# A transformer block with modulation on one core: the MLP's last on-chip buffers, 864 bytes further up

## The chip, the core and the metric

One core of a Trainium2 chip runs the kernel, in one launch. The metric is device time in microseconds (us); lower is better. Where a run has several executions, the median counts.

## The reference

The input is x, 32 sequences of 128 tokens with 576 features (float32), and one conditioning row per sequence. The block is attention and an MLP, each normalised, modulated and gated:

```python
mod = silu(c) @ ada_w.T + ada_b
shift_msa, scale_msa, gate_msa, shift_mlp, scale_mlp, gate_mlp = split(mod, 6)
h = modulate(rmsnorm(x, g1, D), scale_msa, shift_msa)
qkv = h @ qkv_w.T + qkv_b            # 16 heads of 36, q and k normalised
o = softmax(q @ k.T) @ v
x = x + tanh(gate_msa) * (o @ proj_w.T + proj_b)
h2 = modulate(rmsnorm(x, g2, D), scale_mlp, shift_mlp)
m = gelu(h2 @ fc1_w.T + fc1_b) @ fc2_w.T + fc2_b      # 576 -> 2304 -> 576
x = x + tanh(gate_mlp) * m
```

## The kernel before

**Precision.** Each float32 operand of a large product is split into a high and a low part (`..._hi`, `..._lo`), and a product is the sum of three matmuls: hi by hi, hi by lo, lo by hi. ScalarE (ACT) makes the high part, VectorE (DVE) subtracts for the low one.

**Three stages in a row.** TensorE (PE) works through attention sequence by sequence (to about 0.83 ms), then fc1 and the gelu (to about 1.318 ms), then fc2 (to the end).

**fc1** (`fc1_tile`, lines 1537 to 1568; the matmul is line 1567) walks over blocks of sequences: `BLOCKS` has two blocks of 2 sequences, then seven of 4. For each block it makes 9 steps of two 128-feature tiles, and each tile is 14 matmuls into one PSUM bank. The stationary operand (the "weights" of a matmul, loaded by an LDWEIGHTS just before it) is a 128x128 piece of fc1's weights, `w1_hi`, `w1_lo` or `w1_x`. The moving operand is a row of activations: 256 columns in blocks 0 and 1, 512 in blocks 2 to 8. Block 0's activations lie in `h2_hi` and `h2_lo`; block 1 and later ones in two buffers in turn, `hb_hi_1`/`hb_lo_1` and `hb_hi_0`/`hb_lo_0`. Block 0 starts while attention's last sequence is still being finished. ACT applies the gelu (line 1589), DVE makes sums (lines 1599 to 1602), and SyncE stores them in DRAM.

**fc2** (`tensor`, `pair`, line 1780) takes pairs of sequences, 16 in all. It uses a 2x2 matrix scheme with 7 products in place of 8. For one pair, PE goes through 9 K tiles, and in each through 7 products of 3 matmuls: 21 matmuls of 288 columns, 189 a pair, 3024 in all (the last 36 are in `last_tiles`, line 1739). Here the stationary operand is the activation, `a_hi` or `a_lo`, and the moving one is fc2's weight, `w2_hi` or `w2_lo` of the K tile. All nine K tiles of w2 stay on chip. The activations are loaded again from DRAM (line 1623) into six buffers in turn (`a_slot`: tile k of pair p uses buffer (9p + k) mod 6), split by ACT into three `a_hi` buffers in turn (k mod 3, line 1832), and by DVE in place into `a_lo` (line 1916). Since 9 is odd, even pairs use other `a_lo` buffers for a K tile than odd pairs.

**Addresses.** `Places` (from line 97) lays out the MLP's part of SBUF by hand, one region behind the other: fc1's weights, w2's tiles 0 and 1 (`w2_front`), the gelu buffers `g`, `x`, `tail`, a `small` region, then `w2_back` (tile 2 of w2) and the two activation regions `h(1)` and `h(0)`. In fc2 these regions are used a second time: w2's tile 3 and `a_hi_1` lie in `h(1)`; `a_lo_4`, `a_hi_2`, `a_lo_5` and the result buffers `c`, `p1`, `u2`, `u3`, `u4` in `h(0)`. `Places.base` is byte 48,288 of a partition, counted with the reserved area and constants in front. Each region's size is a multiple of 256 bytes up to `small`, so everything ahead of it has the remainder 160 when its address is divided by 256, but for `w2_hi`, whose start lies 8,064 bytes behind `w2_lo` and has 32. The products' slices of w2 start 1,152 bytes apart, so they move between these two remainders; slices of `a` and of w1 are 512 bytes apart and keep theirs.

```python
def small(self):
    return self.tail() + self.C

def w2_back(self):
    return self.small() + 160
```

Of the kernel before, what the change touches and what calls it, by code (L numbers as in the profile page):

```python
# [102 lines left out]
class Places:  # L103
# [29 lines left out]
        return self.tail() + self.C  # L133

    def w2_back(self):
        return self.small() + 160

    def h(self, i):
        return self.w2_back() + self.W2 + (1 - i) * self.H
# [1934 lines left out]
```

## Time and profile before

| what | value |
|---|---|
| median of 3 runs | 1734.61 us (1730.53 to 1741.16) |
| the profiled execution's own time | 1734.3 us |
| its span, first to last instruction | 1732.5 us |
| granted TensorE clock, mean | 0.994 |
| PE busy | 98% of the span |
| VectorE, ScalarE, GpSimd busy | 66%, 55%, 29% |

The span is read from the profile, 1.8 us below the execution's own time. PE's busy share counts matmuls whose ends overlap, so 98% says only that matmuls follow each other without a gap; what one costs is read from the distance between the starts of two that follow each other, or from a piece of the chain of waits divided by its count.

### The profile page before, as it was taken

What the parts mean: (1) busy time and instruction counts of PE and PEld (TensorE: products, weight loads), DVE (VectorE), ACT (ScalarE), POOL (GpSimd) and SP (SyncE); (2) the same over time, 40 slices, a digit from 0 to 9 for tenths busy, and PEclk for the clock granted to TensorE, in tenths of its full rate; (3) what the DMA queues carried; (4) which work ended last, traced back from release to release, by engine and by line L of the source; (5) the groups of instructions that cost most, each with busy time, mean ns of one, the idle gap of its engine ahead of it and who ended that gap; (6) DMA issues with size and microseconds to landing.
All of it is one profiled execution on the core that took longest, in us unless ns stands there. A gap on an engine that the chain in (4) does not pass through costs nothing.

```text
span 1732.5 us, 35575 instructions
## 1 busy us (share of the span) xinstructions
PE 1697.6 (98%) x11672; PEld 1540.6 (89%) x11672; DVE 1139.4 (66%) x2724; ACT 957.7 (55%) x2165; POOL 504.8 (29%) x740
## 2 busy tenths in 40 slices
PE   6999999999999999999999999999999999999998
PEld 3799999999999999998998888888888999999998
DVE  4788888888888888887633433432336666766676
ACT  4777777777777777776754434443434333333332
POOL 1355555565555555554011111111000000000000
PEclk8999999999999999999999999999999999999999
DMA  9501111111011111023546676666356676666665
GB/s 257 159 29 55 37 45 54 54 54 54 33 49 54 54 54 48 34 70 110 183 167 225 219 241 229 231 224 230 132 186 205 206 221 202 208 218 205 200 217 178
DMA packets 111443, 244.04 MB, mean 141 GB/s; under 512 B 12160, under 2 KB 27276, under 8 KB 111376
## 3 DMA queue, kind: packets, MB, share of 16 engines
q1 hardware_dynamic: 111376, 243.17, 43.7%
q8 instruction: 39, 0.64, 0.1%
q14 instruction: 28, 0.23, 0.0%
HBM read 157.97 MB, written 85.16 MB: 140 GB/s over the span
## 4 chain that ended last, share of the span: by engine, by line
PE 94%; DVE 2%; DMA 1%; ACT 1%; SPq 1%; issue 1%; DVEq 0%; ACTq 0%
PE acc L1567 27%; PE acc L1780 22%; PE q_ps L661 20%; PE y_ps L722 7%; PE pt_ps L691 3%; PE ts_ps L681 3%; PE ts_ps L673 2%; PE tk_ps L673 2%; PE o_ps L697 1%; PE y_ps L599 1%; PE y_ps L641 1%; PE y_ps L709 1%; PE acc L1718 1%; PE o_ps L699 1%; DMA ada<-ada_b_dram 1%
## 5 line engine op out<-in xcount | busy, mean ns | idle before, releaser
L1303 POOL TENSOR_TENSOR rpow<-ssg,minus_half 128x8 f32<-128x8 f32 x128 | 221.9, 1734 | 320.6 <-DVE ssg L1200 320.6
L1780 PE MATMUL acc<-w_hi,a_hi 128*128 128x288 f32 x987 | 292.9, 297 | 4.0 <-DVE a_lo L1916 3.8
L1780 PE MATMUL acc<-w_hi,a_lo 128*128 128x288 f32 x987 | 291.4, 295 | 0.0
L1780 PE MATMUL acc<-w_lo,a_hi 128*128 128x288 f32 x987 | 291.1, 295 | 0.0
L1832 ACT ACTIVATE a_hi<-a_lo_raw 128x896 fp32r<-128x896 f32 x144 | 137.0, 952 | 218.1 <-PE acc L1780 217.3
L1589 ACT ACTIVATE g<-acc,fc_b 128x512 f32<-128x512 f32 (+1 forms) x162 | 101.9, 639 | 247.4 <-PE acc L1567 241.6
L897 ACT ACTIVATE pr<-ts_ps,neg_max 128x128 f32<-128x128 f32 x512 | 145.5, 367 | 97.5 <-DVE neg_max L1151 97.4
L1780 PEld LDWEIGHTS acc<-w_hi,a_hi 128*128 128x128 f32 x987 | 185.9, 188 | 7.6 <-issue 4.4
L1599 DVE TENSOR_TENSOR g<-g 128x256 f32<-128x256 f32 (+1 forms) x81 | 31.9, 394 | 237.9 <-ACT g L1589 237.9
L1780 PEld LDWEIGHTS acc<-w_lo,a_hi 128*128 128x128 f32 x987 | 185.7, 188 | 0.0
L1780 PEld LDWEIGHTS acc<-w_hi,a_lo 128*128 128x128 f32 x987 | 185.7, 188 | 0.0
L1916 DVE TENSOR_TENSOR a_lo<-a_lo_raw,a_hi 128x896 fp32r<-128x896 f32 x144 | 156.5, 1087 | 16.8 <-ACT a_hi L1832 15.9
L1567 PE MATMUL acc<-hb_hi,w_hi 128*128 128x512 f32 (+1 forms) x576 | 152.0, 386 | 0.3 <-DVE hb_lo L1890 0.3
L1567 PE MATMUL acc<-hb_hi,w_lo 128*128 128x512 f32 (+1 forms) x576 | 150.0, 382 | 0.0
L1567 PE MATMUL acc<-hb_lo,w_hi 128*128 128x512 f32 (+1 forms) x576 | 149.8, 382 | 0.0
L661 PE MATMUL q_ps<-wq_lo,h_hi 128*128 128x432 f32 x512 | 149.5, 374 | 0.0
L1140 DVE SCALAR_TENSOR_TENSOR pt_lo<-pt_ps,pt_hi 128x512 f16<-128x512 f32 x128 | 87.6, 684 | 81.5 <-ACT pt_hi L905 81.5
L661 PE MATMUL q_ps<-wq_hi,h_hi 128*128 128x432 f32 x512 | 132.3, 380 | 7.5 <-DVE wq_x L1028 6.6
L1567 PEld LDWEIGHTS acc<-hb_lo,w_hi 128*128 128x128 f32 x576 | 104.9, 189 | 22.8
L1567 PEld LDWEIGHTS acc<-hb_hi,w_lo 128*128 128x128 f32 x576 | 104.8, 188 | 22.8
L947 ACT ACTIVATE qs<-ts_ps 108x512 fp32r<-108x512 f32 x128 | 76.6, 598 | 84.3 <-PE ts_ps L673 84.3
L1567 PEld LDWEIGHTS acc<-hb_hi,w_hi 128*128 128x128 f32 x576 | 102.6, 188 | 21.7 <-DVE hb_lo L1890 0.5
(202 smaller groups left out, 3868.7 us busy)
## 6 DMA issues: line engine op xcount, KB each, us to landing
a_lo_raw<-gelu_sums SPq DMA_DIRECT2D x144, 384.0 KB, 3.3
gelu_sums<-g SPq DMA_DIRECT2D x63, 768.0 KB, 4.0
xin<-x_dram SPq DMA_DIRECT2D x32, 288.0 KB, 2.9
xres<-x_dram SPq DMA_DIRECT2D x32, 288.0 KB, 3.2
gate<-gate_msa_rows SPq DMA_DIRECT2D x32, 288.0 KB, 4.0
x_after_attention<-x SPq DMA_DIRECT2D x32, 288.0 KB, 2.1
row<-x_after_attention SPq DMA_DIRECT2D x32, 288.0 KB, 4.4
bias<-gated_fc_bias_rows SPq DMA_DIRECT2D x32, 288.0 KB, 4.7
```

The lines of the kernel that those rows point to most:

```text
L661: ins = nc.tensor.matmul(q_ps[:, g % 2, 0:GC], a[:, k * P:(k + 1) * P], mov, start=(n == 0), stop=(n == 13))
L673: ins = nc.tensor.transpose(dst[0:ST, i * T:(i + 1) * T].bitcast(F32R), stack[:, c:c + ST], ident_r[:, :])
L722: ins = nc.tensor.matmul(y_ps[:, c, 0:NH], a[:, k * P:(k + 1) * P], mov, start=(n == 0), stop=(n == 13))
L897: nc.scalar.activation(pr[:, i * T:(i + 1) * T], ts_ps[:, i * T:(i + 1) * T], ACT.Exp, bias=neg_max[:, i:i + 1]).then_inc(exp_done, 1)
L947: nc.scalar.activation(qs[0:ST, :], ts_ps[0:ST, :], ACT.Copy).then_inc(stack_read, 1)
L1140: nc.vector.scalar_tensor_tensor(out=pt_lo[:, :], in0=pt_ps[:, :], scalar=P_SCALE, in1=pt_hi[:, :], op0=ALU.mult, op1=ALU.subtract).then_i ...
L1303: nc.gpsimd.tensor_tensor(rpow[:, :], ssg[:, :], minus_half[:, :], ALU.pow).then_inc(qk_pow, 1)
L1567: ins = nc.tensor.matmul(dst, w, a, start=(i == 0), stop=(i == len(passes) - 1))
L1589: nc.scalar.activation(g[q % 2][:, 0:pairs, 2 * t:2 * t + 2, :].rearrange("p a s t -> p a (s t)"), banks_of(blk, n)[t].rearrange("p (a s) ...
L1780: ins = nc.tensor.matmul(acc[:, bank, 0:NH], a[:, s, :], w[:, s, :], start=(k == 0 and j == 0), stop=(k == MP - 1 and j == 2))
L1832: nc.scalar.activation(a_hi[k % 3][:, :, :], a_f[s][:, :, :], ACT.Copy).then_inc(a_hi_made, 1)
L1916: nc.vector.tensor_tensor(a_lo[s][:, :, :], a_f[s][:, :, :], a_hi[k % 3][:, :, :].bitcast(F32), ALU.subtract).then_inc(a_split, 1)
```

## The change

One constant in `Places` grows from 160 to 1024, so every buffer from `w2_back` on lies 864 bytes further up. Nothing else changes: no instruction is added, removed or moved on any engine, no shape, no wait, no DMA.

```diff
     def w2_back(self):
-        return self.small() + 160
+        return self.small() + 1024
 
     def h(self, i):
         return self.w2_back() + self.W2 + (1 - i) * self.H
```

The buffers that move, with byte addresses in a partition, worked out from `Places`:

| buffer | used as | before | after | remainder by 256, before | after |
|---|---|---|---|---|---|
| w2_lo_2 (w2_back) | moving, fc2 tile 2 | 170,816 | 171,680 | 64 | 160 |
| w2_hi_2 | moving, fc2 tile 2 | 178,880 | 179,744 | 192 | 32 |
| hb_hi_1, w2_lo_3 | moving, fc1 odd blocks; fc2 tile 3 | 186,944 | 187,808 | 64 | 160 |
| w2_hi_3 | moving, fc2 tile 3 | 195,008 | 195,872 | 192 | 32 |
| hb_lo_1 | moving, fc1 odd blocks | 197,184 | 198,048 | 64 | 160 |
| a_hi_1 | stationary, fc2 | 203,072 | 203,936 | 64 | 160 |
| hb_hi_0, a_lo_4 | moving, fc1 even blocks; stationary, fc2 | 207,424 | 208,288 | 64 | 160 |
| a_hi_2 | stationary, fc2 | 211,008 | 211,872 | 64 | 160 |
| a_lo_5 | stationary, fc2 | 214,592 | 215,456 | 64 | 160 |
| hb_lo_0 | moving, fc1 even blocks | 217,664 | 218,528 | 64 | 160 |
| c, p1, u2, u3, u4 | fc2's results | from 218,176 | from 219,040 | several | several |

The operands that stay: all of w1 and `h2_hi`, `h2_lo` (remainder 160), `a_hi_0` and `a_lo_0` to `a_lo_3` (160), and w2's tiles 0, 1 and 4 to 8 (160 for `w2_lo`, 32 for `w2_hi`).

## Rows read from the trace of the kernel before

**Rows 1.** The page's first part: busy time and share of each engine.

```profile
span 1732.5 us, 35575 instructions
PE 1697.6 (98%) x11672; PEld 1540.6 (89%) x11672; DVE 1139.4 (66%) x2724; ACT 957.7 (55%) x2165; POOL 504.8 (29%) x740
```

**Rows 2.** The page's chain that ended last, by line.

```profile
PE acc L1567 27%; PE acc L1780 22%; PE q_ps L661 20%; PE y_ps L722 7%; PE pt_ps L691 3%; PE ts_ps L681 3%; PE ts_ps L673 2%; PE tk_ps L673 2%; PE o_ps L697 1%; PE y_ps L599 1%; PE y_ps L641 1%; PE y_ps L709 1%; PE acc L1718 1%; PE o_ps L699 1%; DMA ada<-ada_b_dram 1%
```

**Rows 3.** The chain from 838 to 905 us: start us, length us, what, how many.

```profile
845.87 6.71 PE acc L1567 x56
...
853.13 13.39 PE acc L1567 x112
...
867.07 6.57 PE acc L1567 x56
...
874.19 6.57 PE acc L1567 x56
```

**Rows 4.** The same chain over the whole span, its longest pieces.

```profile
1055.66 13.11 PE acc L1567 x56
...
1211.94 13.11 PE acc L1567 x56
...
1322.98 5.54 DMA w_lo_raw<-fc_w_dram
...
1374.75 25.34 PE acc L1780 x189
```

**Rows 5.** Matmul groups of fc1's 512-column blocks, shapes kept apart.

```profile
L1567 PE MATMUL acc<-hb_hi,w_hi 128*128 128x512 f32 x504 | 140.3, 400 | 0.3 <-DVE hb_lo L1890 0.3
...
L1567 PE MATMUL acc<-hb_lo,w_x 128*128 128x512 f32 x126 | 50.3, 399 | 0.0
```

**Rows 6.** Three stretches, all engines: fc1 block 1, block 2, all of fc2.

```profile
core 0: us, PE busy (x) PEld busy (x) DVE busy (x) ACT busy (x) POOL busy (x), PEclk, DMA share, GB/s
859.78:891.50 31.72, 31.72 (x274) 31.72 (x272) 13.49 (x45) 20.81 (x51) 2.19 (x4) 1.00 0.44 154
892.00:953.20 61.20, 61.20 (x272) 49.50 (x273) 18.04 (x43) 24.38 (x50) 10.78 (x10) 1.00 0.63 213
1318.30:1727.90 409.60, 405.64 (x3025) 401.85 (x3024) 279.52 (x473) 145.22 (x162) 0.00 (x0) 1.00 0.67 207
```

**Rows 7.** Timeline of PE: first matmuls of fc2 pair 4's tiles 0, 1, 4 to 7.

```profile
1424.10 0.29 PE L1780 MATMUL acc<-w_hi,a_hi 128*128 128x288 f32 x1
1427.06 0.30 PE L1780 MATMUL acc<-w_hi,a_hi 128*128 128x288 f32 x1
1435.43 0.29 PE L1780 MATMUL acc<-w_hi,a_hi 128*128 128x288 f32 x1
1438.23 0.30 PE L1780 MATMUL acc<-w_hi,a_hi 128*128 128x288 f32 x1
1441.03 0.29 PE L1780 MATMUL acc<-w_hi,a_hi 128*128 128x288 f32 x1
1443.79 0.29 PE L1780 MATMUL acc<-w_hi,a_hi 128*128 128x288 f32 x1
```

**Rows 8.** The same for pair 5's tiles 0, 1, 6, 7, and pair 6's start.

```profile
1449.36 0.29 PE L1780 MATMUL acc<-w_hi,a_hi 128*128 128x288 f32 x1
1452.39 0.30 PE L1780 MATMUL acc<-w_hi,a_hi 128*128 128x288 f32 x1
1466.34 0.29 PE L1780 MATMUL acc<-w_hi,a_hi 128*128 128x288 f32 x1
1469.13 0.30 PE L1780 MATMUL acc<-w_hi,a_hi 128*128 128x288 f32 x1
1474.73 0.29 PE L1780 MATMUL acc<-w_hi,a_hi 128*128 128x288 f32 x1
```

**Rows 9.** Waits from 838 us to the end: waiter, releaser, us, times, longest.

```profile
ACT a_hi L1832 <- PE acc L1780: 217.3, 122, 2.8
...
DVE a_lo_raw L1910 <- DMA a_lo_raw<-gelu_sums: 85.2, 86, 2.3
...
PE acc L1780 <- DVE a_lo L1916: 3.8, 3, 2.3
...
PE acc L1567 <- DVE hb_lo L1890: 0.3, 1, 0.3
```

**Rows 10.** The chain in attention near 264 us: 432-column matmuls of qkv.

```profile
263.56 1.17 PE q_ps L661 x6
```

## The prediction

> **What bounds the kernel now.** I read the page's busy shares first, then the chain of waits by line, then the same chain in order of time. PE is busy for 98% of the span and no other engine for more than 66% [rows 1]. The chain that ended last is made almost wholly of PE's own lines: 27% is fc1's matmul, line 1567, and 22% fc2's, line 1780 [rows 2]. These two lines are the only ones whose operands the change touches; attention's buffers lie where they lay, so nothing before block 1 of fc1, at 859.8 us, should differ.
>
> In both stages PE waits for hardly anything. From 838 us to the end line 1780 waits 3.8 us for `a_lo` and line 1567 0.3 us for `hb_lo`, while ACT waits 217.3 us for PE before it writes `a_hi` [rows 9]. The granted clock is 1.00 in block 1, in block 2 and in all of fc2 [rows 6], the upper of its two levels, 2.4 GHz, so the clock leaves nothing to gain there either. What is left is the rate at which matmuls follow each other, and that the chain shows directly: a piece divided by its count. In fc1's 512-column blocks 56 matmuls take 13.11 us, 234.1 ns each [rows 4]. In block 1, 56 of 256 columns take 6.57 us, 117.3 ns each [rows 3]. In fc2 189 matmuls of 288 columns take 25.34 us, 134.1 ns each with the pauses at a pair's start [rows 4].
>
> The time per column is 0.457 ns in fc1's blocks (234.1 by 512, 117.3 by 256). Two observations say that this rate is not a constant of the chip but depends somewhat on where operands lie:
>
> - Block 0 of fc1 runs the same code as block 1, on the same weights, but reads its moving operand from `h2`. 56 matmuls take 6.71 us and 112 take 13.39 us: 119.8 and 119.6 ns, 0.468 ns per column, against 117.3 in block 1 [rows 3]. Moving and stationary operand both have the remainder 160 (by 256) in block 0; in block 1 and later the moving one has 64.
> - In fc2 even and odd pairs differ only in which `a_lo` buffers a K tile uses. Pair 4 takes 1449.36 - 1424.10 = 25.26 us [rows 7, 8], pair 5 1474.73 - 1449.36 = 25.37 [rows 8]. Tile 6, of which nothing moves, takes 1443.79 - 1441.03 = 2.76 us in pair 4 [rows 7] and 1469.13 - 1466.34 = 2.79 in pair 5 [rows 8]. Tiles 4 and 5 of pair 4, which use moved buffers (`a_hi_1` and `a_lo_4`; `a_hi_2` and `a_lo_5`), take 2.80 us each [rows 7].
>
> So the question is only what the rate becomes once all of these operands share the remainders of the rest, 160 and 32.
>
> **The change part by part.** I make the sum against the profiled execution's own time, 1734.3 us (span 1732.5 and 1.8 around it), which is 0.3 us below the median of the runs.
>
> *Everything that isn't a matmul: 0.* The moved buffers are also written by DMA, ACT and DVE. ACT has 217.3 us of waiting for PE ahead of `a_hi`, and DVE 85.2 us of waiting for landings ahead of its part [rows 9]; over fc2's 409.6 us DVE is busy for 279.5 and ACT for 145.2 [rows 6]. If these engines' instructions or the loads changed by a few per cent that cover would hide it. If the cover were gone, 1% on DVE's 279.5 us would show as at most 2.8 us. The one long DMA wait on the chain, 5.54 us at fc2's start [rows 4], is for a K tile of w2 loaded late (tiles 7 and 8 come last), and those lie where they lay.
>
> *fc2: -1.4 us.* A pair has nine K tiles. Tiles 0 and 6 use `a_hi_0`, `a_lo_0` or `a_lo_3`, and unmoved w2: untouched. The other seven touch at least one moved buffer, or do so in one of the two parities, so 7 x 16 = 112 tiles of 144 may change. From the start of tile 4 to the start of tile 6 in pair 4 two such tiles take 5.60 us, 2.80 each [rows 7]; over the whole of pairs 4 and 5 I take 2.792 as the mean of the seven. That is worked out so: 25.26 + 25.37 = 50.63 [rows 7, 8], less tile 6 twice, 5.55, less tile 0 twice, which holds the pauses at a pair's start and is 1427.06 - 1424.10 and 1452.39 - 1449.36, together 5.99, leaves 39.09 for 14 tiles. The untouched tile takes (2.76 + 2.79) / 2 = 2.775 to 2.78. After the change every tile has operands of the untouched kind, so the touched ones should come to 2.78: 112 x (2.78 - 2.792) = -1.3, with the rounding of the timeline -1.4. The bounds: at the best untouched tile, 2.76, it is 112 x -0.032 = -3.6. At block 0's rate, 0.468 ns per column, a tile is 21 x 288 x 0.468 = 2.83 us, and 112 x 0.038 = +4.3.
>
> *fc1: -2.0 us.* Blocks 2 to 8 have 7 x 9 x 2 x 14 = 1764 matmuls (three operand pairs of 504, two of 126 [rows 5]), 413 us at 234.1 ns. Block 1 has 252, 29.6 us at 117.3. All of their moving operands go from remainder 64 to 160, the remainder of their weights. The trace before has no 512-column matmul with such operands, so the cost is bounded from two rows. The upper end is block 0: 0.468 ns per column gives 239.6 ns for 512 columns, +5.5 x 1764 = +9.7 us, and +2.5 x 252 = +0.6 us in block 1, together +10.3. The lower end is the fastest dense stretch of wide matmuls that I find, qkv: six of 432 columns in 1.17 us, 195.0 ns or 0.4514 ns per column [rows 10]; that gives 231.1 ns for 512, -3.0 x 1764 = -5.3 us, and -0.4 in block 1, together -5.7. I take neither. In fc2 tiles with equal remainders are faster by 0.012 in 2.792, 0.45%; on fc1's 443 us that is -2.0. Block 0 is nearer in code, but it is the only row that says so, it has half the columns, and it is at odds with fc2, where remainder 160 against 160 occurs in every unmoved tile without such a cost. That is a choice, and the range keeps both ends.
>
> Sum: 1734.3 - 1.4 - 2.0 = 1730.9 us, 0.2% below the time before. A measurement of this kernel tells about 1% from no change, so I forecast no change that can be told.
>
> **The rivals.**
>
> *A: fc1 takes block 0's rate.* If 160 against 160 is the bad case in fc1's order of matmuls, all of blocks 1 to 8 go to 0.468 ns per column: +10.3, with fc2's -1.4 it ends at 1743.2, slower than before. For it: same code, same weights, a steady 119.6 to 119.8 over 168 matmuls [rows 3]. Against it: fc2's unmoved tiles, and that block 0 shares PE's stretch with the end of attention. It decides the sign from about 2 ns per 512-column matmul on, since 3.4 us by 1764 is 1.9 ns.
>
> *B: remainders mean nothing.* Then the time stays at 1734.3. Against it stand pairs 4 and 5, the same instructions with 0.11 us between them, again and again in order; but 0.4% is all they show, and block 0 may differ for other reasons. The Trainium skill speaks for this rival: its page "SBUF — State Buffer", section "Who interferes with whom", gives PE two read ports of its own, one for the moving operand and one for LDWEIGHTS, and says that PE never waits on anyone. By that, 864 bytes change no matmul and the sum is 1734.3. The trace agrees only in part, since equal tiles take 2.76 and 2.79 us by the buffers they use [rows 7, 8].
>
> *C: both stages go to the best rate seen.* -5.7 and -3.6: 1725.0. For it, qkv's 0.4514 ns per column; against it, qkv reaches it with other remainders (weights and activations in other places) and 432 columns.
>
> *D: both stages go to block 0's rate.* +10.3 and +4.3: 1748.9. For it, one cause for both; against it, fc2's unmoved tiles would have to stay an exception.
>
> **How the numbers follow.** I give the forecast 0.35, rival A 0.27, B 0.20, C 0.08, D 0.10. No case reaches 1% (17.3 us); what lies beyond comes from what I can't bound: a rate in the 512-column blocks better or worse than any row here, 0.05 and 0.07. The cases' times run from 1725.0 to 1748.9; the runs before spread from 1730.53 to 1741.16, so some 3 us of that go on below, while D's far end may be left out: 1722 to 1748. The forecast's own range is 1728 to 1736.
>
> **What would show it.** In the profile after, everything up to 859.8 us should stand as it did. In the chain, 56 matmuls of block 1 should take about 6.54 us (rival A: 6.71) and 56 of 512 columns about 13.05 (A: 13.42, C: 12.94, B: 13.11). In fc2 tiles 4 and 5 of an even pair should come down from 2.80 to about 2.78, and tile 6 stay. PE's waits should stay under 5 us in each of the two stages. I am wrong in kind if PE's waits grow (a transfer or another engine is then the cause), if attention changes, or if the 512-column matmul leaves 231 to 240 ns.

## The result and the profile after

The changed kernel takes 1719.74 us (median of 6 runs, 1717.73 to 1723.9) against 1734.66 for the kernel before: a ratio of 0.9912, interval 0.989 to 0.9933. It is faster by 15 us, 0.9%. I had forecast 1730.9 and a range of 1722 to 1748, so the time lies below the range. The profiled execution is the slowest of the six, 1723.9 us with a span of 1722.1.

The page's first part and its chain by line, of the changed kernel, look like [rows 1, 2]: still PE, still 98%.

```profile
span 1722.1 us, 35575 instructions
...
PE 1686.9 (98%) x11672; PEld 1539.0 (89%) x11672; DVE 1140.4 (66%) x2724; ACT 958.2 (56%) x2165; POOL 505.9 (29%) x740
...
PE acc L1567 27%; PE acc L1780 22%; PE q_ps L661 20%; PE y_ps L722 7%; PE pt_ps L691 3%; PE ts_ps L681 3%; PE ts_ps L673 2%; PE tk_ps L673 2%; PE o_ps L697 1%; PE y_ps L599 1%; PE y_ps L641 1%; DMA ada<-ada_b_dram 1%; PE y_ps L709 1%; PE acc L1718 1%; PE o_ps L699 1%
```

The difference stands in the pieces of the chain (start us, length us, what, how many), the changed kernel's longest ones:

```profile
848.48 6.71 PE acc L1567 x56
855.74 13.55 PE acc L1567 x112
869.84 6.71 PE acc L1567 x56
...
1054.34 12.74 PE acc L1567 x56
...
1206.30 12.74 PE acc L1567 x56
...
1246.16 63.52 PE acc L1567 x280
1314.11 5.56 DMA w_lo_raw<-fc_w_dram
...
1365.71 25.27 PE acc L1780 x189
```

Read them against [rows 3, 4]. Block 0, which moves nothing, keeps 119.8 ns per matmul (6.71 by 56). Block 1 goes up from 117.3 to the same 119.8. The 512-column blocks go down: 56 matmuls in 12.74 us, 227.5 ns each, where [rows 4] have 13.11 and 234.1. In the longest unbroken piece, 280 matmuls in 63.52 us, it is 226.9. A pair of fc2 takes 25.27 us, 0.07 less.

By stage, from the starts of matmuls in the two traces: block 1 takes 32.77 us in place of 32.22 (+0.55), blocks 2 to 8 414.32 in place of 426.35 (-12.0), fc2 407.81 in place of 409.40 (-1.6). That is -13.1 us. What precedes block 1 was 2.6 us longer in this profiled execution, and its span is 10.4 us shorter. In nine runs below with the same attention code block 1 starts at 855.9 to 859.8 us, here at 862.4 and before at 859.8: the 2.6 us belong to the execution and not to the change. The medians differ by 14.9; the interval reaches from 11.6 to 19.1 us saved (0.0067 and 0.011 of 1734.66), so 13.1 lies inside it.

No other wait that PE depends on moved: the one for fc2's weights is 5.56 us long (5.54 in [rows 4]), and the waits from 838 us on answer to [rows 9] line by line:

```profile
ACT a_hi L1832 <- PE acc L1780: 216.2, 122, 2.8
...
DVE a_lo_raw L1910 <- DMA a_lo_raw<-gelu_sums: 86.2, 86, 2.4
...
PE acc L1780 <- DVE a_lo L1916: 3.8, 3, 2.3
...
PE acc L1567 <- DVE hb_lo L1890: 0.2, 1, 0.2
```

In fc2 the timeline of PE, the first matmuls of tiles 4 to 7 of pair 4, answers to [rows 7]:

```profile
1426.16 0.30 PE L1780 MATMUL acc<-w_hi,a_hi 128*128 128x288 f32 x1
1428.96 0.30 PE L1780 MATMUL acc<-w_hi,a_hi 128*128 128x288 f32 x1
1431.72 0.30 PE L1780 MATMUL acc<-w_hi,a_hi 128*128 128x288 f32 x1
1434.51 0.30 PE L1780 MATMUL acc<-w_hi,a_hi 128*128 128x288 f32 x1
```

Tile 4 takes 2.80 us, tile 5 2.76, tile 6 2.79. Tile 6 took 2.76 before, and none of its operands moved. The granted clock is 1.00 in fc1 and in fc2, as it was before.

### The profile page after: what moved, and what is told of

The parts are those of the page before. It is cut to its first block, busy times and chain, and to the rows that moved or that the text cites. A ratio compares the mean times of both kernels' runs of the same rounds, so it can differ in the third digit from the quotient of the medians.

```text
span 1722.1 us, 35575 instructions
## 1 busy us (share of the span) xinstructions
PE 1686.9 (98%) x11672; PEld 1539.0 (89%) x11672; DVE 1140.4 (66%) x2724; ACT 958.2 (56%) x2165; POOL 505.9 (29%) x740
## 4 chain that ended last, share of the span: by engine, by line
PE 93%; DMA 2%; DVE 1%; ACT 1%; SPq 1%; issue 1%; DVEq 0%; ACTq 0%
PE acc L1567 27%; PE acc L1780 22%; PE q_ps L661 20%; PE y_ps L722 7%; PE pt_ps L691 3%; PE ts_ps L681 3%; PE ts_ps L673 2%; PE tk_ps L673 2%; PE o_ps L697 1%; PE y_ps L599 1%; PE y_ps L641 1%; DMA ada<-ada_b_dram 1%; PE y_ps L709 1%; PE acc L1718 1%; PE o_ps L699 1%
## 5 line engine op out<-in xcount | busy, mean ns | idle before, releaser
L1567 PE MATMUL acc<-hb_lo,w_hi 128*128 128x512 f32 (+1 forms) x576 | 146.3, 376 | 0.0
L661 PE MATMUL q_ps<-wq_hi,h_lo 128*128 128x432 f32 x512 | 122.2, 361 | 0.0
```

What stands on the lines that cost most here:

```text
L661: ins = nc.tensor.matmul(q_ps[:, g % 2, 0:GC], a[:, k * P:(k + 1) * P], mov, start=(n == 0), stop=(n == 13))
L1567: ins = nc.tensor.matmul(dst, w, a, start=(i == 0), stop=(i == len(passes) - 1))
```

## The experiments

"Difference" below is the start address of the moving operand less that of the stationary one, by 256. It was 160 in fc1's blocks 1 to 8 before, and is 0 after; in block 0 it is 0 in both. Each run's numbers are means of the distance from one matmul's start to the next, with breaks left out (PE puts five transposes between some steps), and pieces of the chain. A "settled" distance is a mean that starts with the eleventh after a break.

**Which buffers carry the gain.** First fc1's buffers alone, then all the rest alone.

```diff
# fc1_only: the kernel before, with
-    h_hi = [at(f"hb_hi_{i}", ..., h_at[i]) for i in range(2)]
+    hb_at = [h_at[0] + 864, h_at[1] + 864]
+    h_hi = [at(f"hb_hi_{i}", ..., hb_at[i]) for i in range(2)]
# (hb_lo likewise)
# fc1_back: the changed kernel, with
+    hb_at = [h_at[0] + 160, h_at[1] + 160]
```

> Only fc1's activation buffers hb move up by 864 bytes; all that fc2 uses stays at the addresses of before. Theory 1 (operand start addresses set the distance between fc1's matmuls: moving minus stationary is 0 by 256): 512-column matmuls follow each other in 227 ns as in the changed kernel, 256-column ones of block 1 in 119.8, fc2's pairs stay at 25.25 and 25.37 us; the time falls by about 12 us (0.7%). Rival (the gain comes from the buffers of fc2 or from what DMA, ACT and DVE write): 234 ns stay and the time falls by less than 3 us.

> The changed kernel, with fc1's activation buffers hb alone a further 160 bytes up, so that they have remainder 64 by 256 again (1600 by 2048, before 576), and fc2's buffers as changed. Theory 1: 512-column matmuls go back to 234.2 ns and block 1 to 117.3; the time is that of before less fc2's part, about 1.5 to 2 us below before (0.1%). Theory 2 (what counts is the start by a larger unit than 256, or the place in the memory): another value than 234.2, with 227 possible.

`fc1_only` takes 1721.77 us, a ratio of 0.9925 (0.9896 to 0.9953). Its fc2 lasts 409.4 us as before, its 512-column matmuls follow each other in 227.3 ns. The same piece of its chain:

```profile
1051.70 12.74 PE acc L1568 x56
```

`fc1_back` takes 1731.49 us, a ratio of 0.9982 (0.9969 to 0.9995). Its 512-column matmuls are back at 234.2 ns and block 1 is near its old 117.3 (a mean of 117.9: its first two steps settle at 120.0, the others at 117.3), at addresses that no kernel had before; fc2 keeps its small gain (408.0 us). Its block 1 and a 512-column piece:

```profile
881.12 6.57 PE acc L1568 x56
...
1055.47 13.11 PE acc L1568 x56
```

So fc1's activation buffers carry 11.5 of the 13.1 us, through PE's own rate. The theory that a DMA, ACT or DVE became faster on the moved buffers falls.

**The scan of differences.** The same edit on the changed kernel with other shifts, odd blocks (`hb_1`) and even blocks (`hb_0`) apart: 32 and 64, 96 and 128, 192 and 224, 64 and 256 bytes. Each ran once: 1724.03, 1731.22, 1726.36 and 1719.31 us.

> The changed kernel with hb_1 32 bytes and hb_0 64 bytes further up, fc2 as changed. Moving minus stationary by 256 is 32 in blocks 1, 3, 5, 7 and 64 in blocks 2, 4, 6, 8. Theory 1 (the difference by 256 counts): neither keeps 227 ns; by fc2's order before the change 32 should be the slowest, 235 or more, 64 between. Theory 2 (only the 64-byte remainder counts; 32 as the weights have it is good): 234 in blocks 3, 5, 7 and 227 in blocks 2, 4, 6, 8.

> The changed kernel with hb_1 96 bytes and hb_0 128 bytes further up, fc2 as changed. Differences by 256: 96 in blocks 1, 3, 5, 7 and 128 in blocks 2, 4, 6, 8. Theory 1: 96 slower than 234, 128 about 234; only if the unit were 128 bytes would 128 give 227. Theory 2 (64-byte remainder): 234 in blocks 3, 5, 7 and 227 in blocks 2, 4, 6, 8.

> The changed kernel with hb_1 192 bytes and hb_0 224 bytes further up, fc2 as changed: differences (moving less stationary) by 256 of 192 in blocks 1, 3, 5, 7 and 224 in blocks 2, 4, 6, 8. The scan so far has 227.2 ns at 0, 233.2 at 32, 228.9 at 64, 233.5 at 96, 232.8 at 128, 234.2 at 160. If what counts is the distance from 0 on a ring of 256: 192 about as 64, 229 ns, and 224 about as 32, 233. If the 64-byte remainder decided, 192 and 224 would differ the way 64 and 32 do, odd multiples of 32 slow, but then 128 would be fast too, which it wasn't.

> The changed kernel with hb_1 64 bytes and hb_0 256 bytes further up: differences by 256 of 64 in blocks 1, 3, 5, 7 and 0 again in blocks 2, 4, 6, 8, the latter 0 by 512 too where it was 256 before. If the unit is 256 bytes or less: 227 ns in blocks 2, 4, 6, 8, 228.9 in blocks 3, 5, 7. If the unit is 512 or more: another value than 227 in blocks 2, 4, 6, 8.

| difference | 512 columns, ns | 256 columns (block 1), ns | from |
|---|---|---|---|
| 0 | 227.3 | 119.8 | after, fc1_only, scan_d |
| 32 | 233.2 | 116.9 | scan_a |
| 64 | 228.9 | 116.8 | scan_a, scan_d |
| 96 | 233.5 | 119.9 | scan_b |
| 128 | 232.8 | not run | scan_b |
| 160 | 234.2 | 117.3, 117.9 | before, fc1_back |
| 192 | 233.4 | 113.6 | scan_c |
| 224 | 233.3 | not run | scan_c |

Two pieces each of the chains of `scan_a` (block 2, difference 64; block 3, 32), `scan_c` (block 1, 192; block 3, 192) and `scan_d` (block 2, 0; block 3, 64):

```profile
902.34 12.83 PE acc L1568 x56
...
962.49 13.07 PE acc L1568 x56
```

```profile
869.85 6.37 PE acc L1568 x56
...
975.74 13.06 PE acc L1568 x56
```

```profile
902.29 12.74 PE acc L1568 x56
...
961.93 12.84 PE acc L1568 x56
```

The 64-byte theory falls: 96 and 128 are both slow, 64 is fast. So does a distance on a ring: 192 isn't 64's mirror image. That 32 would be the slowest, carried over from fc2's means before the change, missed too. What holds is that 0 by 512 and 256 by 512 give the same 227, so no unit above 256 shows. And the order isn't the same for 256 columns: 0 is among the slowest there, and 192 the fastest.

With 256 columns the means in the table hide something. The same buffers, at the same difference, settle at two rates within one block. At 64 (`scan_d`) the first two steps settle at 113.3 ns and the others, after the five transposes, at 117.8; at 32 (`scan_a`) it is 117.8 and 116.7; at 160 117.3 throughout before, but 120.0 and then 117.3 in `fc1_back`. Difference 0 (120.0) and 192 (113.3) settle at the same rate after each break. With 512 columns every difference does, to 0.3 ns, but for 128, which varies from 231.9 to 233.4.

**The difference, or the moving operand's own place?** All weights of fc1 had one remainder, so one run moved them too (1722.48 us, a single time).

```diff
-        places = Places(next_at(), early_at, h2_at)
+        places = Places(next_at() + 160, early_at, h2_at)
```

> The changed kernel with the whole layout behind the first two pairs of weights 160 bytes further up: hb and the weights of fc1's steps 2 to 8 both have remainder 64 by 256, while the weights of steps 0 and 1 keep 160. Theory 1 (the difference of moving and stationary counts): 227 ns in steps 2 to 8, 234 in steps 0 and 1. Rival (the moving operand's own remainder counts; 64 is bad, 160 good): 234 ns in all steps.

It is the difference: with both at remainder 64, steps 2 to 8 run at 226.7 to 228.3 ns, and steps 0 and 1, whose weights stayed, at 234.2. The chain shows it in two pieces: one of 56 matmuls (two of steps 2 to 8) takes 12.76 us, and one of 84 (a step 8 and the next block's steps 0 and 1) 19.51, where three steps at 12.76 us for two would take 19.1.

```profile
929.91 12.76 PE acc L1567 x56
943.21 19.51 PE acc L1567 x84
```

**A fixed cost or a rate?** Since 256 columns got slower and 512 faster at the same difference, the cost can't be one rate per column. So a third number of columns; the kernel leaves out the hidden values of every fourth sequence from block 3 on, so its single time, 1660.38 us, can't be set beside the others:

```diff
+        if blk >= 3:
+            count = 3
+            dst = acc[:, 2 * ((blk * MP + n + 1) % 2) + t, 0:count * T]
```

> The changed kernel in which fc1's blocks 3 to 8 compute only three of their four sequences, 384 columns per matmul (the fourth sequence's hidden values are left out), to tell a fixed cost per matmul from a rate per column; hb_1 lies 160 bytes further up (difference 160, blocks 3, 5, 7) and hb_0 256 bytes (difference 0, blocks 4, 6, 8). Fixed cost at difference 0 (119.8 ns with 256 columns and 226.7 with 512, so 0.4176 ns per column and 12.9 fixed): 173.2 ns. A rate per column at difference 0, that of 512 columns, 0.4428: 170.0; that of 256, 0.468: 179.7. At difference 160 (117.3 and 234.2, so a rate of 0.4566 with 0.4 fixed): 175.8.

Pieces of its chain in block 6 (difference 0), from block 6's last step into block 7's first two, and in block 7 (difference 160):

```profile
1130.08 9.73 PE acc L1571 x56
...
1140.37 14.78 PE acc L1571 x84
...
1155.69 9.72 PE acc L1571 x56
```

At difference 0 it is 173.6 ns, where 119.8 (256) and 226.9 (512, the long piece above) put 173.3 on a straight line: 0.418 ns per column and 12.7 to 13 ns fixed. A rate per column is out. The settled distances give the same with less scatter: 120.0, 173.3 and 226.7 ns, 0.417 ns per column and 13.3 fixed. At difference 160 I expected 175.8, and there are two answers. The first two steps of blocks 5 and 7 settle at 176.6 ns (the 84 matmuls of the middle piece take 14.78 us, where 84 at 173.6 would take 14.58); their other steps, after the transposes, and all of block 3 settle at 173.3, the value of difference 0. So 384 columns too have two rates at one difference, and neither lies on the straight line through 117.3 and 234.2.

**Can the other stages have it too?** Four edits on the changed kernel. `qkv_even` lays the qkv weights out at 448 in place of 432 columns per group of heads and puts 224 bytes ahead of `h_hi`, for difference 0 in all four groups. `h_32` puts 32 bytes ahead of `h_hi`. `fc2_64` moves fc2's activation buffers, for 64 and 192 in place of 0 and 128. `all3` is the last two, and block 1 on buffers of its own:

```diff
# qkv_even
-        wq_hi = sb("wq_hi", [P, KF, 3 * D], F32R)
+        wq_hi = sb("wq_hi", [P, KF, G * GP], F32R)       # GP = 448
...
+        sb("space", [P, 56], F32)                        # h_32: 8
         h_hi = sb("h_hi", [P, 2, DX], F32R)
# fc2_64
-        (x_at, x_at + C_BYTES, tail_at, h0_at[1], h_at[0], h_at[0] + 2 * C_BYTES))])
+        (x_at + 192, x_at + C_BYTES + 192, tail_at - 64, h0_at[1] + 64, h_at[0] + 64, h_at[0] + 2 * C_BYTES + 64))])
# all3, besides
+    h1_hi, h1_lo = (at(name, [P, KT, 2, T], F32R, h_at[1] + 192 + i * H_BYTES // 2) ...)
```

> The changed kernel with attention's qkv weights laid out at 448 in place of 432 columns per group of heads and h_hi, h_lo 224 bytes further up, so that the 432-column matmuls of qkv have the difference 0 by 256 in all four groups. Theory 1a (with difference 0 a matmul costs a fixed 13.4 ns over its columns, whatever their number: 119.8 ns with 256 columns, 226.7 with 512): 432 columns take 180 + 13.4 = 193.4 ns in place of a mean of 196.6 to 197, and 1792 of them save 6 us on the changed kernel (0.3%), some 1.2% below before. Theory 1b (a rate per column, as block 0's): 202 ns, 9 us slower than the changed kernel. Theory 1c (the rate per column of the 512-column blocks, 0.443 ns): 191.3 ns, 10 us faster.

> The changed kernel with attention's h_hi and h_lo, and what lies behind them there, 32 bytes further up: qkv's four groups come to the differences 192, 128, 64 and 0 by 256 in place of 224, 160, 96 and 32. If the table of fc1's 512-column blocks holds for 432 columns (0 and 64 fast, the rest 233 to 234): two groups of four gain about 3%, a mean of 194 ns in place of 196.6, 4 to 5 us in all. If runs of 6 to 8 matmuls are too short for a steady state, as with all groups at 0: a mean of 195.5 to 196.5, under 2 us.

> The changed kernel with all of fc2's activation buffers (stationary operands) 64 bytes further up, or 192 or 64 down by the same remainder, so that the differences of moving and stationary by 256 are 64 and 192 in place of 0 and 128 throughout fc2; fc1 as changed. Theory 1 with the table of fc1's 256-column block (119.8 ns at 0, 116.8 at 64, 113.6 at 192) carrying over to 288 columns: matmuls at 129 ns or less on average in place of 132.1, 9 us or more off fc2. With the table of the 512-column blocks (227.2 at 0, 232.8 at 128, 228.9 at 64, 233.3 at 192): no change, 132 to 133 ns. Rival (fc2 alternates between three operand pairs, so that no state settles): 132 to 133 ns.

> The two edits above together, and block 1 of fc1 on buffers of its own 192 bytes up (difference 192, where 256 columns took 113.6 ns). Theory 1 with both tables: block 1 saves 252 x 6.2 ns = 1.5 us, qkv up to 5, fc2 up to 9: 1706 to 1718 us against 1720 for the changed kernel. Rival (only fc1's long unbroken runs settle): 1718 to 1720.

None of the three expectations of `qkv_even` came: its 432-column matmuls take 195.8 ns on average, against 196.6, and in most places of the order they vary by 3 to 5 ns from sequence to sequence. It takes 1722.24 us (0.993, 0.9912 to 0.9949), no better than the changed kernel. `h_32` has 196.3 ns, and one time of 1717.02 us, too few to tell it from the changed kernel's 1717.73 to 1723.9. `fc2_64` has 132.8 ns after a matmul at difference 64 and 131.5 after one at 192, a mean of 132.1 as in the changed kernel, and 1721.41 us (0.9929, 0.9911 to 0.9948). `all3` takes 1717.65 us (0.9907, 0.9891 to 0.9922), which can't be told from the changed kernel's 0.9912; only its block 1 did what was expected, 31.39 us in place of 32.77. Its block 1 and a 512-column piece:

```profile
877.19 6.37 PE acc L1572 x56
...
1046.87 12.74 PE acc L1572 x56
```

## Why the prediction was wrong

- **What bounds it, and that everything but the matmuls costs nothing:** right. PE's waits in fc1 and fc2 are what they were (3.8 and 0.2 us), and `fc1_only` shows that the gain needs no other engine.
- **fc2, -1.4 us:** right in its sum, -1.6, by luck. I expected the touched tiles to come to 2.78 and tile 6 to stay at 2.76, because equal remainders are the better ones. The traces have 2.80 and 2.76 in turn, tile 6 among the 2.80, and `fc2_64`, where no remainders are equal, keeps nearly all of the gain (408.1 us from the first matmul's start to the last's, against 409.4 before and 407.8 after). A tile's time doesn't depend on its own operands alone: before the change tile 2 took 2.80 us in pair 4 and 2.76 in pair 6, with the same buffers. What the tiles ahead leave behind in PE is the likely cause, but no run shows it apart.
- **fc1, -2.0 us:** this term failed; it was -12.0 in blocks 2 to 8 and +0.55 in block 1, together -11.5, outside both of its bounds, -5.7 and +10.3. The prediction's own sign of being wrong in kind came with it: the 512-column matmul left 231 to 240 ns, for 227.3. The step that failed is the one by which I carried a time from one column count to another, "0.468 ns per column gives 239.6 ns for 512 columns". I took what a matmul costs beyond its columns to grow with them. At difference 0 it doesn't: some 13 ns per matmul with 256, 384 and 512 columns (`cols384`). Block 0's row was the right one to read, and block 1 took its very 119.8 ns. Read with a fixed cost and the 0.418 ns per column that `cols384` supports, it gives 119.8 + 256 x 0.418 = 226.8 ns for 512 columns, and -12.9 us in place of +9.7. The lower end was bound by the same mistake, qkv's 0.4514 ns per column: 195.0 ns for 432 is near the straight line too (0.418 x 432 + 13 = 193.6).
- **Rival A:** right for block 1 and its sign reversed for the blocks that count. **Rival C** had the direction, but its 231.1 ns for 512 columns fell short by the same scaling from column to column. **Rival B**, that remainders mean nothing, is out: `fc1_only` and `fc1_back` move the rate to and fro by addresses alone. The Trainium skill's page "SBUF — State Buffer" says in "Who interferes with whom" that PE never waits on anyone and has two independent read ports, one for the moving operand and one for LDWEIGHTS; by that, as rival B took it, no run here would differ from another. The trace agrees as far as other engines go: at difference 0 the settled distance is 226.7 ns in each of blocks 2 to 8, whatever ran beside PE. But the distance between two matmuls depends on the difference of the two operands' addresses, 226.7 or 234.3 ns, and there the measurement decides.
- **The choice between two ends:** I settled on -2.0 by carrying over fc2's 0.45%, from a stage whose difference alternates from matmul to matmul. `fc2_64` shows how little a difference does there.

What is shown: the gain lies in fc1's 512-column matmuls, it comes from the difference of moving and stationary address by 256, and at difference 0 the cost beyond the columns is fixed. For 256 and 384 columns the difference alone doesn't settle the rate, since the same buffers run at either of two. What stays open: why that is so, which memory structure stands behind 256, why the order of the differences changes with the number of columns, and what chooses between two rates. That the choice is made by how a run of matmuls begins fits the traces, as it changes only at a break or a change of buffers, but was not tested. That unbroken runs of equal matmuls settle, and that qkv's runs of 6 to 8 are too short for it, fits `qkv_even` but was only argued; a longer run of 432 columns wasn't tried.

## What to carry to other kernels

Where PE runs matmul after matmul with no wait, read the distance between starts, and take the columns' time and the rest apart with two column counts before carrying a time from one to another. Look at the distances one by one and not only at their mean: two rates in one stage show only there. If the rest is large, move one operand's buffers by some tens of bytes and look again: it costs a run, and 3% of a matmul stage hung on it here. Don't expect one good remainder for all: the best one for 512 columns was among the worst for 256, and in fc2, whose operand pairs alternate, all placements tried lay within 0.5% of each other.

## What the runs showed of the hardware

- 512-column float32r matmuls that follow each other without a wait take 227.3 to 234.2 ns by the addresses of their operands, 256-column ones 113.6 to 119.9, at a granted clock of 1.00, the level of 2.4 GHz.
- At difference 0 by 256 the settled distances are 120.0, 173.3 and 226.7 ns with 256, 384 and 512 columns: 0.417 ns per column, 2.4 columns per ns, and 13.3 ns more per matmul.
- With 256 or 384 columns the same buffers can settle at two rates: 113.3 and 117.8 ns (`scan_d`, block 1), 120.0 and 117.3 (`fc1_back`, block 1), 176.6 and 173.3 (`cols384`, blocks 5 and 7). The rate changed at a break of five transposes.
- After such a break the 512-column distances need about ten matmuls to come to their settled value. Before the change the 252 matmuls of block 8, which no break parts, repeated a pattern of 231 to 238 ns from the first to the last.
